# Node chain: the norms' scaling moved to ScalarE, their sums spread over two half-steps, and the store issued one step later

**Trace summary.** The page is one execution under the profiler, slowest core; times in us unless marked ns, Lnnn a source line. Parts: engine busy times, 40 slices in busy tenths (PEclk is TensorE's granted clock), DMA queues, the critical chain, the costliest instruction groups (busy, mean ns, idle before and its releaser), DMA issues.

```text
span 3871.8 us, 76786 instructions
## 1 busy us (share of the span) xinstructions
PE 3541.5 (91%) x22284; PEld 1591.1 (41%) x22284; DVE 2943.6 (76%) x5953; ACT 2683.1 (69%) x4834; POOL 1428.3 (37%) x1236
## 2 busy tenths in 40 slices
PE   3898898888659999998999999899999999999997
PEld 2555555555423333333333333333333333333332
DVE  3656666566348888887788888878888887888885
ACT  1655555555217888876788887668888766888885
POOL 2333333333143334344433334443433444433432
PEclk9999999999759999998999999989999988999998
DMA  1000000000133444443444444334334443344441
GB/s 28 9 17 9 17 17 9 17 17 9 36 60 60 63 65 61 66 68 59 66 63 63 62 65 72 59 61 67 60 60 68 68 66 60 59 60 66 61 62 30
DMA packets 165186, 191.81 MB, mean 50 GB/s; under 512 B 34672, under 2 KB 89200, under 8 KB 164736
## 3 DMA queue, kind: packets, MB, share of 16 engines
q1 hardware_dynamic: 150784, 184.45, 29.5%
q10 hardware_dynamic: 13952, 1.87, 0.3%
HBM read 23.66 MB, written 8.44 MB: 8 GB/s over the span
## 4 chain that ended last, share of the span: by engine, by line
PE 55%; issue 8%; DVE 4%; POOL 3%; ACT 1%; DMA 1%; SPq 0%; DVEq 0%; POOLq 0%; ACTq 0%
PE b_ps L1424 21%; PE b_ps L1453 17%; PE b_ps L1406 4%; PE b_ps L1497 3%; PE b_ps L1491 2%; PE b_ps L1505 2%; PE b_ps L1477 2%; PE b_ps L1484 2%; DVE b_mx L1238 2%; PE b_ps L1461 1%; ACT b_nrows L1349 1%; PE b_ps L1438 1%; DVE b_hx L1221 0%; DVE b_xi L1221 0%; DVE b_stats L1208 0%
## 5 line engine op out<-in xcount | busy, mean ns | idle before, releaser
L1238 DVE TENSOR_REDUCE b_mx<-b_ps 128x1 f32<-128x512 f32 x3072 | 1955.4, 684 | 361.4 <-PE b_ps L1424 339.4
L1317 ACT ACTIVATE b_prob<-b_ps 128x512 f32<-128x512 f32 x3072 | 1665.3, 594 | 400.1 <-PE b_ps L1438 390.7
L1424 PE MATMUL b_ps<-b_kst,b_qst 48*128 48x512 f32 x3072 | 1172.4, 460 | 79.8 <-DVE b_mx L1238 58.6
L1438 PE MATMUL b_ps<-b_qst,b_kst 50*128 50x512 f32 x3072 | 1164.8, 456 | 2.0 <-ACT b_prob L1317 2.0
L1424 PEld LDWEIGHTS b_ps<-b_kst,b_qst 48*128 48x128 f32 x3072 | 481.2, 191 | 971.5 <-DVE b_mx L1238 775.8
L1453 PE MATMUL b_ps<-b_prob,b_vaug 128*32 128x512 f32 x6144 | 844.2, 622 | 0.0
L1155 POOL TENSOR_TENSOR b_qp<-b_qf,b_splitter 128x512 f32<-128x512 f32 x96 | 99.9, 1041 | 1132.0 <-ACT b_qf L1333 1132.0
L1438 PEld LDWEIGHTS b_ps<-b_qst,b_kst 50*128 50x128 f32 x3072 | 482.0, 189 | 15.8 <-ACT b_prob L1317 12.2
L555 DVE TENSOR_TENSOR a_hidden<-a_ps,a_dec 128x512 f32<-128x512 f32 x256 | 174.9, 690 | 234.3 <-PE a_ps L753 134.1
L633 ACT ACTIVATE a_absd<-a_ps 128x512 f32<-128x512 f32 x256 | 152.5, 596 | 223.9 <-PE a_ps L742 203.3
L1453 PEld LDWEIGHTS b_ps<-b_prob,b_vaug 128*32 128x32 f32 x6144 | 122.1, 109 | 275.3 <-issue 187.5
(11 more groups left out here) (213 smaller groups left out, 4762.4 us busy)
## 6 DMA issues: line engine op xcount, KB each, us to landing
b_kst<-b_kp SPq DMA_DIRECT2D x576, 128.0 KB, 4.5
b_qst<-b_qp SPq DMA_DIRECT2D x576, 128.0 KB, 4.5
a_x<-in_x SPq DMA_DIRECT2D x16, 256.0 KB, 3.0
x_mid<-a_xn SPq DMA_DIRECT2D x16, 256.0 KB, 2.3
b_xi<-x_mid SPq DMA_DIRECT2D x16, 256.0 KB, 2.9
b_xo<-x_mid SPq DMA_DIRECT2D x16, 256.0 KB, 2.7
out<-b_hx SPq DMA_DIRECT2D x16, 256.0 KB, 2.6
a_modb<-mod_rows SPq DMA_DIRECT2D x16, 192.0 KB, 3.5
```

What stands on the lines that cost most here:

```text
L1238: ve.tensor_reduce(mx[s % 2][:, k // CH, k % CH:k % CH + 1], s1_bank[(PAIRS * s + k) % SRING], AX.X, ALU.max).then_inc(max_done.sem, 1)
L1317: ac.activation(prob[n % PRING][:, k % 4, :], s2_bank[(PAIRS * s + k) % SRING], ACT.Exp).then_inc(exp_done.sem, 1)
L1424: pe.matmul(s1_bank[(PAIRS * s + k) % SRING], qst[s % RING][rows, h % 4, c * P:(c + 1) * P].bitcast(FP32R), kst[s % RING][rows, h % 4, :]. ...
L1438: pe.matmul(s2_bank[(PAIRS * s + k) % SRING], kst[s % RING][rows, j, c * P:(c + 1) * P].bitcast(FP32R), qst[s % RING][rows, j, :].bitcast( ...
```

**Starting point.**

| what | value |
|---|---|
| timed, median of 3 | 3858.31 us (3854.31 to 3863.71) |
| profiled execution, its own time | 3873.67 us |
| span of the profiled execution | 3871.8 us |
| TensorE busy (matmul) | 3541.5 us, 91% |
| VectorE busy | 2943.6 us, 76% |
| ScalarE busy | 2683.1 us, 69% |
| GpSimd busy | 1428.3 us, 37% |
| mean granted TensorE clock | 0.953 of full |

**Reference program.**

```python
h = _layernorm(x, axis=-1) * (1 + cb) + sb           # the input norm ("new batch")
nodes = {-1: h}
for c in range(6):                                    # the node chain
    q = ew[c, 0] * (nodes[in_q] @ We[eq] + be[eq])
    k = ew[c, 1] * (nodes[in_k] @ We[ek] + be[ek])
    v = ew[c, 2] * (nodes[in_v] @ We[ev] + be[ev])
    o = _mha(q, k, v, Wq[c], Wk[c], Wv[c], Wo[c])     # 8 heads, full softmax over 512 keys
    nodes[c] = act_w[c] * o + q
x = x + gb * (_layernorm(nodes[5]) * ln_g + ln_b)     # the output norm ("finished batch")
```

**Modification.** The four VectorE instructions that subtract the mean and scale go away for both norms. VectorE now makes one [128, 4] product, minus mean times root, and ScalarE does the scaling as four activations, x times root plus that product, each of 128x128. In an input norm the statistics stay at half-step 1, their aggregation comes at half-step 2, the product at 5, and ScalarE's scaling at 8 (before: sums at 1, scaling at 3); GpSimd takes the root before splitting k and modulates after it. In an output norm the statistics stay at half-step 13, the aggregation moves to 14, the product is at 15 and ScalarE's scaling at half-step 0 of the next step, behind that half-step's exponentials. The store is issued one step later, behind the stacking of q. Input and output norms have roots of their own. The loop body starts at step 2 of a round instead of 1, so that the work that follows a round's end fits in.

```diff
-            def norm_scale(it, n, src, dst, rstd_c, out_c):
+            def norm_shift(it, n, shift_by, root, rstd_c, bias_c):
                 ve.wait_ge(rstd_c.sem, rstd_c.at(it, n))
-                for c in range(CH):
-                    ins = ve.tensor_scalar(dst[:, c, :], src[:, c, :], mv[:, c, 0:1], rstd[:, c, :], ALU.subtract, ALU.mult)
-                ins.then_inc(out_c.sem, 1)
+                ve.scalar_tensor_tensor(shift_by[:], mv[:, :, 0:1], -1.0, root[:], ALU.mult, ALU.mult).then_inc(bias_c.sem, 1)
...
-                    if hs == 1 and INPUT <= t < INPUT + LANES and valid(SLOTS):
-                        input_sums(it, LANES + t - INPUT)
-                    if hs == 3 and INPUT <= t < INPUT + LANES and valid(SLOTS):
-                        input_scale(it, LANES + t - INPUT)
+                    if INPUT <= t < INPUT + LANES and valid(SLOTS):
+                        if hs == 1:
+                            input_stats(it, LANES + t - INPUT)
+                        if hs == 2:
+                            input_sums(it, LANES + t - INPUT)
+                        if hs == 5:
+                            input_shift(it, LANES + t - INPUT)
...
-                    if hs == 13 and t >= 1 and last_node(t - 1):
-                        output_sums(it, t - 1)
-                    if hs == 15 and t >= 1 and last_node(t - 1):
-                        output_scale(it, t - 1)
+                    if ended(t, valid) and last_node(t - 1):
+                        if hs == 13:
+                            output_stats(it, t - 1)
+                        if hs == 14:
+                            output_sums(it, t - 1)
+                        if hs == 15:
+                            output_shift(it, t - 1)
...
+            def input_scale(it, n):
+                ac.wait_ge(h_bias.sem, h_bias.at(it, n))
+                for c in range(CH):
+                    ins = ac.activation(xi[n % 2][:, c, :], xi[n % 2][:, c, :], ACT.Identity, bias=h_shift[:, c, :], scale=h_root[:, c, :])
+                ins.then_inc(h_out.sem, 1)
...
+            def output_scale(it, s):
+                n = lane(s)
+                ac.wait_ge(o_bias.sem, o_bias.at(it, n))
+                for c in range(CH):
+                    ins = ac.activation(hx[n % 2][:, c, :], hx[n % 2][:, c, :], ACT.Identity, bias=o_shift[:, c, :], scale=o_root[:, c, :])
+                ins.then_inc(o_norm.sem, 1)
...
+                    if hs == 0 and ended(t, valid, 2) and last_node(t - 2):
+                        output_scale(it, t - 2)
...
+                    if hs == 8 and INPUT <= t < INPUT + LANES and valid(SLOTS):
+                        input_scale(it, LANES + t - INPUT)
...
                 if INPUT <= t < INPUT + LANES and valid(SLOTS):
-                    input_norm(it, LANES + t - INPUT)
+                    input_root(it, LANES + t - INPUT)
                 if valid(t + 3):
                     split(it, t + 3, k_ready, kf, kp, k_stacked, k_split)
-                if t >= 1 and last_node(t - 1):
+                if INPUT <= t < INPUT + LANES and valid(SLOTS):
+                    input_modulate(it, LANES + t - INPUT)
+                if ended(t, valid) and last_node(t - 1):
                     output_rstd(it, t - 1)
...
                     store_max(it, t + 1, 0)
+                if ended(t, valid, 2) and last_node(t - 2):
+                    store(it, lane(t - 2))
                 if valid(t + 3):
                     stack(it, t + 3, kp, K_PART, k_split, kst, k_stacked)
                 if valid(t + 1):
                     store_max(it, t + 1, 1)
-                if t >= 1 and last_node(t - 1):
+                if ended(t, valid) and last_node(t - 1):
                     load_again(it, lane(t - 1))
-                    store(it, lane(t - 1))
```

More of the change, by code:

```diff
@@ L984, in node_chain_phase @@
         node = [[sb(f"node{n}_{i}", [P, T]) for i in range(5)] for n in range(LANES)]
-        stats, mv, var, rstd = sb("stats", [P, CH, 6]), sb("mv", [P, CH, 2]), sb("var", [P, CH, 1]), sb("rstd", [P, CH, 1])
+        stats, mv, var = sb("stats", [P, CH, 6]), sb("mv", [P, CH, 2]), sb("var", [P, CH, 1])
+        h_root, o_root, h_shift, o_shift = (sb(n, [P, CH, 1]) for n in ("h_root", "o_root", "h_shift", "o_shift"))
         hx = [sb(f"hx{n}", [P, CH, D]) for n in range(2)]
@@ L1010, in node_chain_phase @@
         h_stats, h_aggr, h_eps, h_out = (count(n, 1, LANES) for n in ("h_stats", "h_aggr", "h_eps", "h_out"))
+        h_bias, o_bias = (count(n, 1, LANES) for n in ("h_bias", "o_bias"))
         h_rstd, h_scaled, h_ready, h_turned, n0_ready = (count(n, 1, LANES) for n in
@@ L1057, in scored, with ended @@
             return (t + 1, hs + UNITS) if hs < UNITS else (t + 2, hs - UNITS)
+        def ended(t, valid, ago=1):
+            return t >= ago and valid(t - ago)
         def run(eng, inputs, time):
@@ L1063, in run @@
                 inputs(0, n)
-            for t in range(-3, 1):
+            for t in range(-3, 2):
                 time(0, t, lambda s: s >= 0)
             with eng.Fori(0, B // LANES - 1) as it:
-                for t in range(1, SLOTS + 1):
+                for t in range(2, SLOTS + 2):
                     time(it, t, lambda s: True)
-            for t in range(1, SLOTS + 1):
+            for t in range(2, SLOTS + 2):
                 time(B // LANES - 1, t, lambda s: s < SLOTS)
@@ L1140, in _, with input_root, input_modulate @@
             rows = [P, CH, D]
-            def input_norm(it, n):
+            def input_root(it, n):
+                gp.wait_ge(h_out.sem, h_out.at(it, n - 1))
                 gp.wait_ge(h_eps.sem, h_eps.at(it, n))
-                gp.tensor_tensor(rstd[:], var[:], minus_half[:], ALU.pow).then_inc(h_rstd.sem, 1)
+                gp.tensor_tensor(h_root[:], var[:], minus_half[:], ALU.pow).then_inc(h_rstd.sem, 1)
+            def input_modulate(it, n):
                 gp.wait_ge(h_out.sem, h_out.at(it, n))
@@ L1148, in input_norm @@
                 gp.tensor_tensor(xi[n % 2][:], xi[n % 2][:], modi[n % 2][:, 0:1, :].broadcast_to(rows), ALU.add).then_inc(h_ready.sem, 1)
+            def input_norm(it, n):
+                input_root(it, n)
+                input_modulate(it, n)
             def split(it, s, ready, whole, parts, stacked, done):
@@ L1167, in output_rstd @@
                 gp.wait_ge(o_eps.sem, o_eps.at(it, n))
-                gp.tensor_tensor(rstd[:], var[:], minus_half[:], ALU.pow).then_inc(o_rstd.sem, 1)
+                gp.tensor_tensor(o_root[:], var[:], minus_half[:], ALU.pow).then_inc(o_rstd.sem, 1)
             def output(it, s):
@@ L1204, in _, with norm_stats @@
             ve.wait_ge(filled, 1)
-            def norm_sums(it, n, src, eps, stats_c, aggr_c, eps_c):
+            def norm_stats(it, n, src, stats_c):
                 for c in range(CH):
@@ L1209, in norm_sums @@
                 ins.then_inc(stats_c.sem, 1)
+            def norm_sums(it, n, eps, stats_c, aggr_c, eps_c):
                 ve.wait_ge(stats_c.sem, stats_c.at(it, n))
@@ L1216, in norm_sums, with input_stats, input_shift @@
                 ve.tensor_scalar(var[:], mv[:, :, 1:2], eps, None, ALU.add).then_inc(eps_c.sem, 1)
-            def norm_scale(it, n, src, dst, rstd_c, out_c):
+            def norm_shift(it, n, shift_by, root, rstd_c, bias_c):
                 ve.wait_ge(rstd_c.sem, rstd_c.at(it, n))
-                for c in range(CH):
-                    ins = ve.tensor_scalar(dst[:, c, :], src[:, c, :], mv[:, c, 0:1], rstd[:, c, :], ALU.subtract, ALU.mult)
-                ins.then_inc(out_c.sem, 1)
+                ve.scalar_tensor_tensor(shift_by[:], mv[:, :, 0:1], -1.0, root[:], ALU.mult, ALU.mult).then_inc(bias_c.sem, 1)
+            def input_stats(it, n):
+                ve.wait_ge(x_in[n % 2].sem, x_in[n % 2].at(it, n // 2))
+                norm_stats(it, n, xi[n % 2], h_stats)
             def input_sums(it, n):
[L1225 to L1229, removed]
+                norm_sums(it, n, 1e-5, h_stats, h_aggr, h_eps)
+            def input_shift(it, n):
+                norm_shift(it, n, h_shift, h_root, h_rstd, h_bias)
             def input_norm(it, n):
+                input_stats(it, n)
                 input_sums(it, n)
-                input_scale(it, n)
+                input_shift(it, n)
             def maxima(it, s, half_step):
@@ L1265, in finish_node, with output_stats, output_sums, output_shift @@
                 ve.scalar_tensor_tensor(x[:], misc, w["bo"][:, c:c + 1], x[:], ALU.add, ALU.add).then_inc(node_ready.sem, 1)
-            def output_sums(it, s):
+            def output_stats(it, s):
                 n = lane(s)
                 ve.wait_ge(o_copied.sem, o_copied.at(it, n))
[L1270 to L1274, removed]
+                norm_stats(it, n, hx[n % 2], o_stats)
+            def output_sums(it, s):
+                norm_sums(it, lane(s), 1e-6, o_stats, o_aggr, o_eps)
+            def output_shift(it, s):
```

(41 more changed lines are left out.)

**Effect.** The edit saved 1.6% of the run time.

The changed kernel takes 3800.86 us (median of 4 runs, 3790.72 to 3809.14) against 3861.01 us for the kernel before in the same session: a ratio of 0.9842, 95% interval [0.9823, 0.986], or 60 us faster. That lies in the forecast range, but the forecast summed up to a gain of 107 us. A change of less than 2% counts as "same" here, and this one is 1.6%.

A forecast was written before the change was run, and what follows sets the result against it. Plain steps were taken as bound by TensorE at full clock, 26.2 us, norm steps as lengthened by stops and half clock. Gains of 36 us a round, 107 in three, took 3858 to about 3752 us; predicted 3755, range 3735 to 3815.

The forecast's parts named there:

- a gain of 107 us: Three rounds of norm steps: 4 x 1.4 us for input and 4 x 7.5 us for output, 36 us a round.
- where the loss sat: Norm steps: four input and four output norms lose about 51 us a round, some 150 us in three.
- a second case: Output steps: the clock still falls, only VectorE's 3.47 and 1.11 us return, 55 us, giving 3803 us; no chance given.
- one tiny product: Input and output norms: all that VectorE keeps of each scaling once its 3.47 and 1.11 us are taken away.
- 28.5 us at nearly full clock: Output steps: their expected length after the change, from 37.25 and 35.84 us at clock 0.82 to 0.86.
- 7.5 us a step: Output steps: the gain counted for each, four to a round.
- the forecast's mechanism: Output steps: freeing VectorE, which owes the row maxima, of 3.47 us shortens TensorE's 3.36 us stop and the half clock behind.
- ScalarE has the room: ScalarE's four scalings: at most 2.4 us, mostly fitting into slack, as it is busy 22.7 of 28.9 us.
- The forecast's way to a slower kernel: Input steps: ScalarE's lump delays exponentials, TensorE stops, clock falls; about 36 us each, 84 us more, 3942 us; slower 0.04.
- the 27.5 forecast: Input steps: expected length of about 27.5 us after the change, from 28.9 us.

**Why the prediction was right on the direction and too large on the size.**

**Right: where the loss sat.** The forecast read it from the steps with output norms: about 36 us instead of 26.2, a TensorE stop of 3.36 us behind VectorE's four scalings, and half clock behind the stop. Those 12 steps fell to 30.8 us, and the most that half clock can have cost around the norms fell from 63 to 26 us in the profiled executions. The measured ratio is 0.9842, 60 us.

**Luck: the number near the edge of the range.** The forecast had a second case, in which the clock goes on falling and only VectorE's own 3.47 and 1.11 us come back, 55 us. The measured 60 us lie next to that number, but not by its mechanism: output steps gained 5.2 us each in the profiled executions, more than VectorE's 3.47, and the clock did recover for the most part. The range of 3735 to 3815 us held this outcome; the chances did not fit the range. They gave 0.93 to "faster" and 0.03 to "same", though everything from some 3781 us up is a change of less than 2%, and so is the measured 1.6%.

**The main cause.** In output steps VectorE's scalings ran beside GpSimd's splitting of q and took 3.47 us in place of 1.11; meanwhile the row maxima were late, and TensorE stopped for 3.36 us and went on at half clock. The change takes them out of that stretch, and it moves the store so that q is stacked ahead of it. Both are needed in what was run, and neither alone gained anything: with the scaling back on VectorE and the store left late, the kernel took 3887.74 us (1.0065 of the kernel before); with the scaling on ScalarE and the store alone put back, 3871.97 us (1.0024). The collision itself was shown by giving the output scaling back to VectorE at a half-step in which GpSimd stands still: 1.11 us for the four, output steps of 29.4 us on average at full clock, 3783.19 us (0.979 [0.9765, 0.9816]). So the output norms' part of the gain did not need ScalarE; it needed the other place. (The input norms stayed on ScalarE in that run.)

**Wrong: "one tiny product" costs nothing.** The forecast put output steps at 28.5 us at nearly full clock, and gave no working for that figure. They took 30.8, 12 x 2.3 = 28 us too much. (Its sum counted 7.5 us a step as the gain; from its own two steps of 37.25 and 35.84 us it would be 8.0.) The product of [128, 4] stayed in the stretch in which GpSimd splits q, waited for GpSimd's instruction and took 1.23 us (0.15 in an input step); ScalarE waited 1.35 us for it and TensorE still stopped for 1.43 us. Without the product in output norms the kernel took 3777.50 us, with output steps of 29.3 us, all at full clock: about 22 us hang on it. The forecast had the means to see this, as the trace before shows the same four scalings at 1.11 us in input steps, where GpSimd stood still and waited for them, and at 3.47 in output steps; it read the 3.47 us as work and not as a collision. GpSimd's wait in the trace before:

```profile
1679.20 1.27 POOL L1146 TENSOR_TENSOR b_xi<-b_xi,b_modi 128x512 f32<-128x512 f32 x1 [3.04 <-DVE b_xi L1221]
```

What is left of the 28 us, 0.8 us a step, was not pursued. It may be TensorE's own extra work, which the forecast did not name: an output step has 4 or 8 more transposes than a plain one, 0.66 us for four.

**Wrong: the store was left out of the sum.** The forecast did not price the store. It is not a gain of its own but the second limit in line: before, SyncE's queue already stood up to 14.7 us for the finished batch, with q's stacking behind it, but TensorE was later still and waited for q twice only. With VectorE's delay gone and the old store, TensorE waited for q twelve times, 44.5 us in total. By the forecast's mechanism, VectorE's relief alone, the kernel would have gained with the old store too, and it did not (3871.97 us). That the change moved the store as well is luck as far as the forecast goes.

**Wrong: the step behind the four output steps.** Two such steps took 31.2 and 32.5 us before and 34.5 and 33.8 after, 4.6 us lost that the forecast did not count. The loop's branch now falls there, and TensorE stops there for 2.02 and 2.44 us with no other engine shown as the reason; before, such stops of 2.46 and 2.16 us stood in the fourth output step. So a part of what the output steps gained only changed its place. How long this step takes differed from kernel to kernel (30 to 38 us among the runs in which the store comes late). That the branch makes the stop was not tried.

**Right: ScalarE has the room.** The forecast gave its scalings at most 2.4 us and let most of it vanish in slack. They took 1.65 us for four, and with only one of the four left in output norms the kernel took 3795.07 us (0.9828 [0.9799, 0.9857]), no difference that can be measured. The Trainium skill, page "ScalarE: Activation LUTs", section "What ACT_TABLE_LOAD costs", gives 186 ns plus 0.833 ns for each column and about 93 ns for each pointer operand, which for 128 columns and two pointers is an estimate of 479 ns; the trace has 478 (median of 64). The forecast's way to a slower kernel, that this lump would stop TensorE in input steps, did not happen: their clock stayed at 1.00 and they fell from 28.7 to 27.6 us, near the 27.5 forecast.

**No part of it: the spread sums.** With the norms' statistics and aggregation back in one half-step the kernel took 3792.73 us (0.9824 [0.9803, 0.9846]), like the changed kernel.

**What to carry to other kernels.**

When the same instruction has two durations in one trace (here 1.11 and 3.47 us for four), ask first what ran beside it, and move it in time before moving it to another engine. A small VectorE instruction left beside GpSimd's long ones can still cost nearly a whole GpSimd instruction (0.15 us became 1.23); the row maxima, which read PSUM, lost nothing there. And when one delay is taken away, look for what was as late behind it, here a store ahead of a needed load in an in-order queue: only the two moves together gave 1.6%.

**What the runs showed of the hardware that was not expected.**

A VectorE product on [128, 4] took 0.15 us between GpSimd's instructions and 1.23 us (median of 16) beside one, until GpSimd's instruction ended. Before the change TensorE's granted clock fell to half behind each of the stops of 3.35 to 3.36 us in one round; after it, behind stops of 1.42 to 1.43 us, only in six of the twelve output steps: it stayed at 1.00 after the stop that ends at 1793.30 and fell (0.72 in the stretch 1822 to 1825, products of 0.79 us at 1825.55) after the equally long one that ends at 1823.05. What tells these two apart the runs do not show.
